# Gathers paced by a shorter free run and by earlier ties to matrix-engine steps

**Profile.** How to read it: one execution, slowest core, us unless ns; L and a number is a source line. 1 busy time by engine, 2 the same in 40 slices (tenths; PEclk the granted TensorE clock), 3 DMA queues, 4 the chain that set the end, 5 groups by cost and what they waited for, 6 DMA issues and landing times.

```text
span 1257.0 us, 45338 instructions
## 1 busy us (share of the span) xinstructions
PE 1136.2 (90%) x17376; PEld 409.1 (33%) x17376; DVE 958.8 (76%) x833; ACT 930.2 (74%) x6893; POOL 636.2 (51%) x751
## 2 busy tenths in 40 slices
PE   1467699999998999999999999989998899999999
PEld 0122233333333333333343333333333333333333
DVE  0258579999975679999976579989984568998980
ACT  0158577988655689999857688998965667998971
POOL 7886456665565545555555645544554444550000
PEclk9989899999999999999999999999998999999999
DMA  4122122322322123223222223222231222222100
GB/s 167 40 51 64 38 82 67 87 54 76 88 62 60 41 61 86 64 63 87 76 65 68 59 61 83 63 61 82 63 83 36 62 59 61 82 62 69 44 24 0
DMA packets 34199, 81.80 MB, mean 65 GB/s; under 512 B 12144, under 2 KB 12672, under 8 KB 33856
## 3 DMA queue, kind: packets, MB, share of 16 engines
q1 hardware_dynamic: 13472, 57.88, 14.7%
q0 software_dynamic: 20480, 21.01, 8.6%
q10 hardware_dynamic: 32, 0.01, 0.0%
HBM read 78.84 MB, written 0.01 MB: 63 GB/s over the span
## 4 chain that ended last, share of the span: by engine, by line
PE 50%; ACT 21%; issue 10%; DVE 9%; POOL 8%; DMA 2%; DVEq 0%; ACTq 0%
PE Ups L707 20%; ACT PB L548 18%; PE Zps L727 10%; PE Ups L700 8%; PE Ups L748 8%; DVE P L645 5%; POOL stage L530 4%; POOL VN L530 3%; DVE PB L634 2%; PE Ups L686 2%; PE Ups L755 2%; DVE zB L618 2%; POOL rest L527 2%; ACT P L567 1%; ACT V L560 1%
## 5 line engine op out<-in xcount | busy, mean ns | idle before, releaser
L548 ACT ACTIVATE PB<-PB 128x64 f32<-128x64 f32 x3344 | 801.0, 242 | 108.8 <-DVE PB L634 105.8
L645 DVE TENSOR_TENSOR P<-Ups,V 128x1024 f32<-128x1024 f32 x504 | 601.7, 1218 | 219.1 <-PE Ups L707 216.5
L530 POOL DMA_INDIRECT stage<-tbl,idx x512 | 483.2, 944 | 409.8 <-PE Ups L707 189.2
L548 ACT ACTIVATION_READ_ACCUMULATOR PB<-PB 128x1 f32 x3344 | 630.4, 189 | 0.0
L707 PE MATMUL Ups<-V,wf 64*32 64x512 f32 x8384 | 552.0, 603 | 37.0 <-ACT V L560 24.1
L634 DVE TENSOR_TENSOR PB<-Ups,VN 128x1024 f32<-128x1024 f32 x256 | 311.7, 1219 | 41.6 <-PE Ups L700 34.7
L700 PE MATMUL Ups<-wf,V 64*32 64x512 f32 x4096 | 281.9, 602 | 11.0 <-ACT V L560 5.0
L727 PE MATMUL Zps<-P,sel 64*32 64x512 f32 x4192 | 287.4, 597 | 0.0
L707 PEld LDWEIGHTS Ups<-V,wf 64*32 64x32 f32 x8384 | 153.5, 108 | 324.7 <-issue 184.6
L530 POOL DMA_INDIRECT VN<-tbl,idx x128 | 121.1, 946 | 93.8 <-PE Ups L707 43.6
L727 PEld LDWEIGHTS Zps<-P,sel 64*32 64x32 f32 x4192 | 83.6, 108 | 142.4 <-issue 135.5
(11 more groups left out here) (23 smaller groups left out, 110.7 us busy)
## 6 DMA issues: line engine op xcount, KB each, us to landing
wf<-w_units SPq DMA_DIRECT2D x84, 640.0 KB
stage<-tbl,idx POOLq DMA_INDIRECT x512
VN<-tbl,idx POOLq DMA_INDIRECT x128, 2.5
w1s<-w SPq DMA_DIRECT2D x1, 1792.0 KB
w2s<-w SPq DMA_DIRECT2D x1, 512.0 KB
idx<-ids SPq DMA_DIRECT2D x1, 320.0 KB, 2.9
z<-dense_t SPq DMA_DIRECT2D x4, 32.0 KB, 2.1
y<-z ACTq DMA_DIRECT2D x4, 2.0 KB
```

Of the source, the lines that this page charges most:

```text
L530: pool.indirect_dma_start(out=natural_rows(m, t)[:, D * f:D * f + D], out_offset=None, in_=tables[field][:, :], in_offset=bass.IndirectOff ...
L548: last = act.activation(p, p, ACT.Copy, accum_out=zB[:, t, at:at + 1])
L645: dve.tensor_tensor(p, Ups[:, slot, :, :rows], v, ALU.mult).then_inc(mul_done, 1)
```

**Old kernel.**

- time, median of 3 runs: 1256.35 us (1253.33 to 1259.62)
- profiled execution's own time: 1258.82 us
- its span: 1257.0 us
- PE busy: 1136.2 us (90%)
- DVE busy: 958.8 us (76%)
- ACT busy: 930.2 us (74%)
- POOL busy: 636.2 us (51%)

**Computes.**

```python
e = stack([tbl_f[ids[:, f]] for f in range(40)], axis=1)   # 2048 x 40 x 64
i_idx, j_idx = triu_indices(40, k=1)                       # 780 pairs
viW = einsum('bpd,pde->bpe', e[:, i_idx], W)               # W: 780 x 64 x 64
z = einsum('bpe,bpe->bp', viW, e[:, j_idx])
h = concatenate([z, dense_ctx], axis=1)                    # 2048 x 796
h = maximum(h @ W_top1 + b_top1, 0)                        # 512 wide
h = maximum(h @ W_top2 + b_top2, 0)                        # 256 wide
y = h @ W_top3
```

**Patch.** The free run has 6 pairs in place of 10. From the time 62 of the model on, gathers are tied to PE steps; while fewer than 60 main units are done, they are written 1.5 us apart from 62 on, and a step that comes after a wait for a pair gets as many gathers as fell due meanwhile. The model now follows POOL's own time apart, for when a pair has landed. The rest before an untied gather is the short memset (128 columns) in all of group 0, in place of its first 10 pairs.

```diff
--- before.py
+++ after.py
@@ -242,7 +242,7 @@
                if x % PAIRS >= JP and (stage_index(m) - stage_index(x)) % STAGE_SLOTS == 0)
 
 
-RUN_PAIRS = 10
+RUN_PAIRS, TIES_US, RAMP_UNITS = 6, 62.0, 60
 MLP_APART = 10
 
 
@@ -315,12 +316,12 @@
     steps += [(ztr_at(g), ("ztr", g, 0)) for g in range(GROUPS)]
     steps += [(mlp_at(g, m), ("mlp", g, m)) for g in range(GROUPS) for m in range(MLP_STEPS)]
     steps = [s for _, s in sorted(steps, key=lambda x: x[0])]
-    landed, end = {}, 8.0
+    landed, end = {}, 5.0
     for m in range(RUN_PAIRS):
         end += gathers(m) * (GATHER_US + PAUSE_US)
         landed[m] = end + 2.2
-    out, marks, count, now, due, pair = [], [], {"main": 0, "red": 0, "mlp": 0, "ztr": 0}, 0.0, end, 0
-    issued = RUN_PAIRS
+    out, marks, count, now, due, pair = [], [], {"main": 0, "red": 0, "mlp": 0, "ztr": 0}, 0.0, TIES_US, 0
+    issued, pool = RUN_PAIRS, end
     for at, step in enumerate(steps):
         if step[0] == "main":
             need = pair_needed(step)
@@ -328,8 +329,9 @@
                 while pair not in landed:
                     marks.append(None)
                     due = max(due, now) + GATHER_US + REST_US
+                    pool = max(pool + GATHER_US, due)
                     if len(marks) == sum(gathers(m) for m in range(RUN_PAIRS, issued + 1)):
-                        landed[issued] = due + LAND_US
+                        landed[issued] = pool + LAND_US
                         issued += 1
                 now = max(now, landed[pair]) + STEP_US["tr"] + (1.3 if pair == need else 0)
                 out.append(("tr", *divmod(pair, PAIRS)))
@@ -342,16 +344,21 @@
         now += step_us(step)
         count[step[0]] += 1
         room = int(step_us(steps[at + 1]) / 1.9) if at + 1 < len(steps) else 0
+        room = max(room, 1 + int((now - due) / SPACE_US[0]) if count["main"] < RAMP_UNITS else 0)
         if due > now + (0.9 if room > 1 else 0):
             continue
         for extra in range(max(room, 1)):
             if issued == GROUPS * PAIRS or step[0] == "ztr" or not stage_free(issued, pair):
                 break
             marks.append(None if extra else (step[0], count[step[0]]))
-            if extra + 1 >= room:
-                due = max(now + 1.9 * extra - 1.0, due) + SPACE_US[issued // PAIRS]
+            if count["main"] < RAMP_UNITS:
+                pool, due = max(pool + GATHER_US + PAUSE_US, now), due + SPACE_US[0]
+            else:
+                pool = max(pool + GATHER_US, now + 1.9 * extra)
+                if extra + 1 >= room:
+                    due = max(now + 1.9 * extra - 1.0, due) + SPACE_US[issued // PAIRS]
             if len(marks) == sum(gathers(m) for m in range(RUN_PAIRS, issued + 1)):
-                landed[issued] = now + 1.9 * extra + LAND_US
+                landed[issued] = pool + LAND_US
                 issued += 1
     return out, marks
 
@@ -524,7 +531,7 @@
                             pool.wait_ge({"main": main_done, "red": red_done, "mlp": mlp_done}[kind], count)
                         elif (m, t, f) > (0, 0, 0):
                             rests += 1
-                            pool.memset(rest[:, :] if m >= RUN_PAIRS else rest[:, :P128], 0.0).then_inc(rested, 1)
+                            pool.memset(rest[:, :] if m >= PAIRS else rest[:, :P128], 0.0).then_inc(rested, 1)
                             pool.wait_ge(rested, rests)
                         field = 2 * (PAIRS - 1 - r) + f
                         pool.indirect_dma_start(
```

**Predicted.** The matrix engine was taken to starve for gathered pairs in the first group and be nearly full later; of at most 15 us plus a little clock, 14 us were taken, giving 1242 us, 8 times in 10 between 1231 and 1256.

**Outcome.** The edit saved 2.8% of the run time.

| | before | after |
|---|---|---|
| time, median of 8 runs each | 1256.06 us (1253.33 to 1259.62) | 1220.66 us (1219.47 to 1221.95) |
| profiled execution's own time | 1258.82 us | 1220.31 us |
| its span | 1257.0 us | 1218.5 us |
| PE busy | 1136.2 us | 1121.6 us |
| PE idle (span less busy) | 120.8 us | 96.9 us |

The changed kernel takes 0.9717 of the time before, 95% interval 0.9705 to 0.9729: 35 us less. Of the 38.5 us between the two spans, 23.9 are PE's idle time and 14.6 its busy time, though the work is the same; so the clock has a part in it as well.

The account below looks back on a forecast made before the run.

Parts of the forecast that it names:

- The gathers are late because their pacing breaks at the end of the free run.: First group: a free gather follows every 1.44 us; the next one after the free run waits 3.74 us for a PE step.
- The eleventh pair lands near 129.5 us and the twelfth near 140, for 137 and 155.: First group, behind the shortened free run: gathers 81 to 88 land near 129.5 us instead of 137, the twelfth pair's near 140.
- At most 15 us and a little from the clock are won in the ramp, 14 of them kept.: First group: at most the second gap, 15 us, plus a little clock; 14 us taken, some idle passing to VectorE and ScalarE.
- Everything later shifts along, since its gathers are tied to PE steps; its order changes by a few microseconds either way.: All after the first group's gain: the rest only moves along with PE steps, a few microseconds either way.
- Strongest way to the other side, POOL stands behind steps that wait for a pair, in pairs 6 to 9.: Pairs 6 to 9, formerly free: 3.74 us lost for each of four pairs gives 1271 us; slower had chance 0.11.

**Why the prediction was right in direction and 21 us short.**

The main cause of the 35 us (1256.06 to 1220.66 us): pairs of fields reached PE too late, because their gathers were held back behind PE's waits for other pairs. It happened at two times. In the ramp of the first group, in which PE can do only the units of the pairs that have arrived, it cost about 16 us: with the ramp of the change, but the ties of the later groups set back to where they were, the kernel took 1241.5 us for 1257.87. At the starts of the second and fourth group it cost about 19 us: with only the model's spacing of the second group's ties cut from 1.6 to 1.45 us, and the ramp untouched, the kernel took 1238.64 us. The sum of the two, 35.6 us, is the whole gain to within the 2 us by which the kernel before moves between sets of runs.

- *The gathers are late because their pacing breaks at the end of the free run.* Right. With the 24 gathers behind the free run of the kernel before tied to a step long done, and nothing else changed, its median fell from 1255.9 to 1244.38 us. With eight old ties put into the changed kernel, POOL stood still for 7.58 us, PE waited 4.23 us for the landing, and the time rose from 1220.66 to 1225.96 us. The prediction saw a wait of 3.74 us; the larger ones of 6.27 and 6.29 us lay further on, one for each turn of a circle, POOL waiting for a unit behind the very transpose that waits for POOL's last gather.
- *The eleventh pair lands near 129.5 us and the twelfth near 140, for 137 and 155.* Right: their last gathers start at 125.7 and 136.0 us. With the 2.44 and 2.46 us that the two landings took before, they land near 128 and 138.5 us (an estimate); PE transposes them at 130.7 and 142.5 us without a wait for the landing.
- *At most 15 us and a little from the clock are won in the ramp, 14 of them kept.* Right in size: counted by the products that DVE finishes, the changed kernel is ahead by 17.1 us at the 71st, the peak, and by 14.0 us at the 201st of 780, just behind the first group; the kernel that had this part alone won 16.4 us. The clock's part wasn't little: of the 15.5 us that the stretch from the 41st to the 71st product became shorter, 10.0 are PE's idle time and 5.5 its busy time, at a clock of 1.00 for 0.85.
- *Everything later shifts along, since its gathers are tied to PE steps; its order changes by a few microseconds either way.* This is the step that failed, and with it the total, which came out below the range of 1231 to 1256 us: the sum had nothing for the later groups, and they gave about 19 us. The later gathers don't merely shift: their place among PE's steps changed. From the 13th pair on, the transposes of pairs stand 4 to 16 main units earlier, to the last group, because one gather is written every 1.5 to 1.8 us and an early start is never given back. In the kernel before, this lead was too short at the starts of the second and the fourth group. POOL stood still there for 5.29 and 4.82 us behind PE's steps, as in the ramp; PE waited 1.2 and 2.4 us for gathered pairs and 4.8 and 4.1 us for ACT's copy of pairs just transposed; and the clock fell: 85.4 us for what now takes 77.8, and 49.4 us for what now takes 36.7. The busy tenths of the profile before showed both dips, PE at eight tenths in the 13th, 31st and 32nd slices and the clock at eight tenths in the 31st. They were left out of the sum, since nothing in the diff acts there by name.
- *Strongest way to the other side, POOL stands behind steps that wait for a pair, in pairs 6 to 9.* It didn't come in the changed kernel: the last gathers of these pairs start 0.7 to 2.6 us earlier than before. The danger was real, though: with one gather to a step in place of several, POOL stood still for 3.44, 2.02 and 3.09 us before gathers of three of these pairs. That kernel took 1223.88 us, about 3 us more than the changed one, where the prediction priced this at 15.
- *That the free run became shorter* counts for little by itself: with a free run of ten pairs and the line of the change behind it the kernel took 1223.66 us, 3.0 us more, and 1.6 us more by the ratios to the kernel before.

Open: why the start of the third group never lacked lead, how much more lead would still pay, and whether at the later starts the earlier gathers or the earlier transposes are what counts, since the model moves both. The shorter rest wasn't tried alone either; in the ramp before, the stretch that was lost holds two of the long rests, 0.54 us each for 0.22 after.

**What to carry to other kernels.**

When one engine issues transfers at the pace of another that waits for these transfers, look in the trace for the circle: an issuer of transfers that is idle for several microseconds and released by the first step behind a wait for its own last transfer. Tie each transfer to a step ahead of the wait for the transfers just before it, and check it for each one, since eight ties out of place cost 5 us. And ask of a paced stream how far it runs ahead of its use at each later stage: a lead won once is carried on, and a change far up the stream can pay as much hundreds of microseconds behind the place where it acts as at that place.

**What the runs showed of the hardware.**

Short waits on PE cost twice here, once as idle time and once by the clock. In the kernel before, PE was idle for 1.14 and then 2.54 us around 960 us; the granted clock in the windows was 1.00 over 950 to 960 us, 0.70 over 960 to 965 and 0.81 over 965 to 975, and the fourteen matmul records of the network's first layer that followed took 8.25 us, for 6.28 in the same kernel 24 us later. In the timeline of PE, kernel before:

```profile
962.90 1.96 PE L707 MATMUL Ups<-V,wf 64*32 64x512 f32 x16 [2.54 <-ACT V L560]
964.79 8.25 PE L748 MATMUL Ups<-z,w1s 128*128 128x512 f32 x14
```

```profile
988.83 6.28 PE L748 MATMUL Ups<-z,w1s 128*128 128x512 f32 x14
```

A granted clock between 0.5 and 1 in a window is a mix of two levels, 1.2 and 2.4 GHz: the sixteen records of one main unit took 1.96 us at 962.90 us and 1.09 at 972.97, a factor of 1.8. The Trainium skill, "TensorE: Matmul & The Clock Gate", section "Part 1: The HAM clock gate", states that the gate knows these two levels and that activity releases the throttle; the trace agrees: the granted clock was 0.50 over 962.9 to 965 us, behind the waits, and 1.00 over 970 to 973, after PE had worked on without a pause. Over the span PE's busy time fell by 14.6 us for the same instructions, 38% of the 38.5 us between the two spans: here an estimate from idle time alone would have been too small by that part.
